# Rows of x loaded and biased beside the first gather pass; the switch stage normalised on ScalarE with a wide argmax; the denominators of the second GAT projection by one transfer

### What does this kernel compute?

```python
h = gcn_conv(layernorm(x), edges, W_conv, b_conv)      # segment sums of gathered rows
x = x + h @ W_lin + b_lin
xf = layernorm(x)
logits = xf @ router_w.T + router_b
idx = argmax(logits, axis=-1)                          # 32 experts, one for each token
x = x + relu(relu(xf @ W1[idx] + b1[idx]) @ W2[idx] + b2[idx])
...
# gat layer 0, then layer 1 on its relu
out = segment_sum(hp[src] * exp(e - emax[dst]) / denom[dst], dst) + bias[0]
h = relu(out)
hp = h @ W[1]; el = hp @ attn_l[1]; er = hp @ attn_r[1]
```

### What was edited?

`SecondGraph`, which runs beside the GCN pass, now also loads the bias vectors, `W_lin` and all of x into `g.tokens`, computes `b_conv @ W_lin + b_lin`, and adds it to one group of x at each of the chunks 38, 42, ... 62, on VectorE. The switch stage loses that load, that setup and the additions on GpSimd. In it the normalised rows come from ScalarE (scale and shift by partition), the sums use four banks instead of two and are issued one group ahead of the turns, and the argmax is five operations over a whole group instead of `max` and `max_index` for each tile. A new function replaces `project` for gat1: one transfer brings partition 0's denominators to a [49, 128] tile, TensorE turns it, VectorE inverts the [128, 49] result once, and the inverse is applied as the scale of the copy out of PSUM; the bias is multiplied by the denominator first, so that the clip can stand before the division.

```diff
+        self.b_conv, self.w_lin, self.b_lin = m.sbuf("b_conv", [P, 1]), m.sbuf("w_lin", [P, D]), m.sbuf("b_lin", [P, D])
+        self.bias_at = {38 + 4 * gi: gi for gi in range(NG)}
...
         sp.dma_start(self.sources, edges[0].rearrange("(p f) -> p f", p=P)).then_inc(self.edges_in, 16)
         sp.dma_start(self.keys[1][:, 0:F].bitcast(I32), edges[1].rearrange("(p f) -> p f", p=P)).then_inc(self.edges_in, 16)
+        with self.nc.allow_non_contiguous_dma(reason="biases by partition"):
+            sp.dma_start(self.b_conv[:, :], self.io["b_conv"].rearrange("(p o) -> p o", o=1)).then_inc(self.bias_in, 16)
+        sp.dma_start(self.w_lin[:, :], self.io["W_lin"]).then_inc(self.bias_in, 16)
+        sp.dma_start(self.b_lin[:, :], self.io["b_lin"].partition_broadcast(P)).then_inc(self.bias_in, 16)
+        x_rows = self.io["x"].rearrange("(t p) d -> p t d", p=P)
+        for gi in range(NG):
+            sp.dma_start(self.g.tokens[:, gi * G:(gi + 1) * G, :], x_rows[:, gi * G:(gi + 1) * G, :]).then_inc(self.x_in[gi], 16)
...
+        if c == 1:
+            dve.wait_ge(self.bias_in, 3 * 16)
+            dve.tensor_scalar(self.b_wide[:, :], self.g.ones[:, :], self.b_conv[:, 0:1], None, ALU.mult).then_inc(self.bias_made, 1)
+        if c == 3:
+            dve.wait_ge(self.bias_made, 2)
+            dve.tensor_tensor(self.b_lin[:, :], self.b_lin[:, :], self.g.bank[4][:, 0:D], ALU.add).then_inc(self.bias_made, 1)
+            dve.wait_ge(self.bias_made, 3)
+        if c in self.bias_at:
+            gi = self.bias_at[c]
+            rows = self.g.tokens[:, gi * G:(gi + 1) * G, :]
+            dve.wait_ge(self.x_in[gi], 16)
+            dve.tensor_tensor(rows, rows, self.b_lin[:, :].unsqueeze(1).broadcast_to([P, G, D]), ALU.add)
...
+        if c == 2:
+            pe.wait_ge(self.bias_made, 1)
+            self.nc.tensor.matmul(self.g.bank[4][:, 0:D], self.b_wide[:, :], self.w_lin[:, :], start=True, stop=True).then_inc(self.bias_made, 1)
...
+def project_second(nc, io, g):
...
+        xt = m.sbuf("xt", [P, 2, 2, G * P])
...
+            @block.sync
+            def _(sp):
+                sp.dma_start(den_rows[:, :], g.acc[0:1, 2, 0:NPAD].rearrange("o (t n) -> o t n", n=P)).then_inc(den_in, 16)
+                for c in (0, 1):
+                    sp.dma_start(bias[:, c:c + 1], io["bias"][0][c * P:(c + 1) * P].rearrange("(p o) -> p o", o=1)).then_inc(bias_in, 16)
+                sp.dma_start(wt[:, :, 0:D], io["W"][1].rearrange("(c p) n -> p c n", p=P)).then_inc(w_in, 16)
+                sp.dma_start(att[:, 0, :], io["attn_l"][1].partition_broadcast(P)).then_inc(w_in, 16)
+                sp.dma_start(att[:, 1, :], io["attn_r"][1].partition_broadcast(P)).then_inc(w_in, 16)
...
+                for gi in range(NG):
+                    sp.wait_ge(taken, gi * G + G)
+                    sp.dma_start(rows[:, gi * G:(gi + 1) * G, :], trow[:, gi % 2]).then_inc(stored[gi % 2], 16)
...
+                pool.memset(trow[:, :, :, OUT:], 0.0).then_inc(cleared, 1)
...
+                def biased(gi):
+                    nodes = slice(gi * G * P, (gi + 1) * G * P)
+                    if gi >= 2:
+                        dve.wait_ge(made, (gi - 1) * G)
+                    for c in (0, 1):
+                        dve.scalar_tensor_tensor(out=xt[:, gi % 2, c, :], in0=g.acc[:, 2, nodes], scalar=bias[:, c:c + 1], in1=g.acc[:, c, nodes],
+                                                 op0=ALU.mult, op1=ALU.add).then_inc(summed, 1)
+
+                dve.wait_ge(bias_in, 32)
+                biased(0)
+                biased(1)
+                dve.wait_ge(w_in, 48)
+                for side in (0, 1):
+                    for c in (0, 1):
+                        dve.tensor_tensor_reduce(out=prod[:, c, :], in0=wt[:, c, 0:D], in1=att[:, side, :], scale=1.0, scalar=0.0,
+                                                 op0=ALU.mult, op1=ALU.add, accum_out=wt[:, c, D + side:D + side + 1])
+                        dve.drain()
+                dve.nop().then_inc(w_done, 1)
+                dve.wait_ge(dens, 1)
+                dve.reciprocal(inv_den[:, :], g.bank[7][:, 0:NT]).then_inc(inverted, 1)
+                for gi in range(2, NG):
+                    biased(gi)
...
+                pe.wait_ge(den_in, 16)
+                nc.tensor.transpose(g.bank[7][:, 0:NT], den_rows[:, :], g.ident[0:NT, 0:NT]).then_inc(dens, 1)
+                pe.wait_ge(w_done, 1)
+                for gi in range(NG):
+                    pe.wait_ge(xt_ready, 2 * gi + 2)
+                    for t in range(G):
+                        n = gi * G + t
+                        if n >= 7:
+                            pe.wait_ge(taken, n - 6)
+                        for c in (0, 1):
+                            last = nc.tensor.matmul(g.bank[n % 7][:, 0:OUT], xt[:, gi % 2, c, t * P:(t + 1) * P], wt[:, c, :], start=c == 0, stop=c == 1)
+                        last.then_inc(made, 1)
...
+                def positive(gi):
+                    for c in (0, 1):
+                        act.wait_ge(summed, 2 * gi + c + 1)
+                        act.activation(xt[:, gi % 2, c, :], xt[:, gi % 2, c, :], ACT.Relu).then_inc(xt_ready, 1)
+
+                act.wait_ge(cleared, 1)
+                positive(0)
+                for gi in range(NG):
+                    if gi + 1 < NG:
+                        positive(gi + 1)
+                    act.wait_ge(inverted, 1)
+                    if gi >= 2:
+                        act.wait_ge(stored[gi % 2], 16 * (gi // 2))
+                    for t in range(G):
+                        act.wait_ge(made, gi * G + t + 1)
+                        act.activation(trow[:, gi % 2, t, 0:OUT], g.bank[(gi * G + t) % 7][:, 0:OUT], ACT.Copy, scale=inv_den[:, gi * G + t:gi * G + t + 1]).then_inc(taken, 1)
...
+    SUM_BANKS = (0, 1, 6, 7)
...
-                pool.wait_ge(setup, 3)
-                for gi in range(NG):
-                    pool.wait_ge(x_in[gi], 16)
-                    v = x[:, gi * G:(gi + 1) * G, :]
-                    pool.tensor_tensor(v, v, blin_all[:, :].unsqueeze(1).broadcast_to([P, G, D]), ALU.add).then_inc(shifted, 1)
...
-                dve.wait_ge(w_in, 16 * 5)
-                dve.tensor_scalar(bconv_wide[:, :], g.ones[:, :], bconv[:, 0:1], None, ALU.mult).then_inc(setup, 1)
-                dve.wait_ge(setup, 2)
-                for c in (0, 1):
-                    dve.tensor_copy(rwt[:, c, :], g.bank[1][:, c * EXPERTS:(c + 1) * EXPERTS])
-                dve.tensor_tensor(blin_all[:, :], blin_all[:, :], g.bank[0][:, 0:D], ALU.add).then_inc(setup, 1)
+                dve.tensor_scalar(rank[:, :], g.iota[:, 0:EXPERTS], -1.0, float(EXPERTS), ALU.mult, ALU.add)
+                ranks = rank[:, :].unsqueeze(1).broadcast_to([P, G, EXPERTS])
 
                 def gcn_added(gi):
-                    dve.wait_ge(shifted, gi + 1)
                     for t in range(G):
                         at = gi * G + t
                         if t % 2 == 0:
                             dve.wait_ge(sum_made, gi * 4 + t // 2 + 1)
-                        ins = dve.scalar_tensor_tensor(out=x[:, at, :], in0=g.bank[t // 2 % 2][:, t % 2 * D:(t % 2 + 1) * D], scalar=g.dinv[:, at:at + 1],
+                        ins = dve.scalar_tensor_tensor(out=x[:, at, :], in0=g.bank[SUM_BANKS[t // 2]][:, t % 2 * D:(t % 2 + 1) * D], scalar=g.dinv[:, at:at + 1],
                                                        in1=x[:, at, :], op0=ALU.mult, op1=ALU.add)
                         if t % 2 or t == G - 1:
                             ins.then_inc(sum_read, 1)
                     dve.drain()
-                    norm.vector(dve, x[:, gi * G:(gi + 1) * G, :], xn[:, gi * G:(gi + 1) * G, :], gi, xn_ready)
+                    for t in range(G):
+                        dve.bn_stats(parts[:, t, :], x[:, gi * G + t, :])
+                    dve.drain()
+                    for t in range(G):
+                        dve.bn_aggr(mv[:, t, :], parts[:, t, :])
+                    dve.drain()
+                    dve.tensor_scalar(var[:, :], mv[:, :, 1], EPS, None, ALU.add).then_inc(var_ready, 1)
+                    if gi == 0:
+                        dve.wait_ge(setup, 1)
+                        for c in (0, 1):
+                            ins = dve.tensor_copy(rwt[:, c, :], g.bank[4][:, c * EXPERTS:(c + 1) * EXPERTS])
+                        ins.then_inc(setup, 1)
+                    dve.drain()
+                    dve.wait_ge(root_ready, gi + 1)
+                    if gi:
+                        dve.wait_ge(xn_ready, gi)
+                    newton(dve, var[:, :], root[:, :], inv[:, :], tmp[:, :])
+                    dve.scalar_tensor_tensor(out=shift[:, :], in0=mv[:, :, 0], scalar=-1.0, in1=inv[:, :], op0=ALU.mult, op1=ALU.mult).then_inc(scale_ready, 1)
 
                 def route(gi):
                     dve.wait_ge(logit_made, gi + 1)
```

(141 more changed lines are left out.)

### Where does the old version spend its time?

One profiled execution on the slowest core, in us unless ns is written; L12 is line 12 of the kernel. 1 busy time (PEld: TensorE's weight loads), 2 busy tenths in 40 slices (PEclk: granted clock), 3 DMA queues, 4 the chain that ended last, 5 costly groups with the idle time before them and its releaser, 6 DMA issues. The chain is left out here.

```text
span 6036.3 us, 89341 instructions
## 1 busy us (share of the span) xinstructions
PE 3735.2 (62%) x20883; PEld 3115.0 (52%) x20883; DVE 3159.7 (52%) x11820; ACT 2374.2 (39%) x8685; POOL 3731.7 (62%) x3910
## 2 busy tenths in 40 slices
PE   4663344344536467777764777777747777777772
PEld 2343333333425367667753666766645555555552
DVE  8835555556633545444454444444545555555557
ACT  4552233232113144444442444444424444444440
POOL 3006777777333477777743777777357777777760
PEclk9966665555658678788887888888758888888885
DMA  2012111112224433333323333333331111111115
GB/s 78 3 59 57 52 52 52 52 52 54 73 82 145 141 107 108 108 107 108 107 66 95 107 107 107 107 107 108 100 91 32 35 35 33 35 35 35 33 31 217
DMA packets 286879, 469.99 MB, mean 78 GB/s; under 512 B 75239, under 2 KB 210168, under 8 KB 284834
## 3 DMA queue, kind: packets, MB, share of 16 engines
q0 software_dynamic: 146016, 302.49, 20.2%
q1 hardware_dynamic: 140355, 161.89, 8.2%
HBM read 373.37 MB, written 90.72 MB: 77 GB/s over the span
## 5 line engine op out<-in xcount | busy, mean ns | idle before, releaser
L888 POOL DMA_INDIRECT gat_rows<-table_gat,g_src_of x1664 | 1581.5, 950 | 705.7 <-issue 483.2
L1261 ACT ACTIVATE g_acc<-bank 128x381 f32 (+2 forms) x3584 | 1337.8, 373 | 66.9 <-issue 5.6
L1189 PE MATMUL bank<-gat_onehot,gat_rows 128*128 128x128 f32 x6656 | 1225.6, 313 | 188.8 <-DVE gat_onehot L1069 148.4
L888 POOL DMA_INDIRECT router_rows<-table_router,g_src_of x1088 | 1061.4, 976 | 352.7 <-issue 320.6
L1189 PEld LDWEIGHTS bank<-gat_onehot,gat_rows 128*128 128x128 f32 x6656 | 1015.2, 219 | 273.2 <-DVE gat_onehot L1069 204.2
L888 POOL DMA_INDIRECT gcn_rows<-table_gcn,g_src_of x832 | 822.2, 988 | 253.4 <-issue 253.4
L1189 PE MATMUL bank<-gcn_onehot,gcn_rows 128*128 128x128 f32 x1664 | 402.2, 429 | 651.0 <-DMA gcn_rows<-table_gcn,g_src_of 607.3
L1189 PEld LDWEIGHTS bank<-gcn_onehot,gcn_rows 128*128 128x128 f32 x1664 | 360.7, 324 | 692.7 <-DMA gcn_rows<-table_gcn,g_src_of 635.4
L1191 PE MATMUL bank<-gat_onehot,g_ones 128*128 128x128 f32 x3328 | 717.9, 301 | 0.0
L1259 ACT ACTIVATE gat_first_col<-bank 128x3 f32<-128x3 f32 x1664 | 283.8, 171 | 1072.5 <-PE bank L1191 841.4
L1069 DVE TENSOR_SCALAR gat_onehot<-g_iota,gat_rel_now,gat_wcol 128x128 f32<-128x128 f32 x1664 | 579.9, 352 | 6.6 <-issue 1.6
(11 more groups left out here) (453 smaller groups left out, 5285.4 us busy)
## 6 DMA issues: line engine op xcount, KB each, us to landing
gat_rows<-table_gat,g_src_of POOLq DMA_INDIRECT x1664
expert_out<-g_acc SPq DMA_DIRECT2D x100, 256.0 KB
router_rows<-table_router,g_src_of POOLq DMA_INDIRECT x1088
mix_outs<-expert_out SPq DMA_DIRECT2D x4, 3584.0 KB
gcn_rows<-table_gcn,g_src_of POOLq DMA_INDIRECT x832
table_gat<-project_gat_trow SPq DMA_DIRECT2D x14, 910.0 KB, 4.2
tokens_in<-sort_blank SPq DMA_DIRECT2D x10, 1024.0 KB
g_acc<-tokens_in SPq DMA_DIRECT2D x40, 256.0 KB, 2.7
```

The costliest lines, as they stand in the source:

```text
L888: pool.indirect_dma_start(rows[:, slot // B, slot % B, :], None, row_ap, bass.IndirectOffsetOnAxis(g.src[:, at:at + 1], 0)).then_inc(gathe ...
L1189: last = nc.tensor.matmul(out[:, k * P:(k + 1) * P], rows[:, b % RING, j, k * P:(k + 1) * P], onehot[:, j % SLOTS, :], start=True, stop=True)
L1261: act.activation(acc[0:ROWS, 0:blocks, bass.ds(at + 1, P - 1)], src[:, :, 1:P], ACT.Copy).then_inc(moved, 1)
```

### How long did it take before?

| what | before |
|---|---|
| median time of 3 runs | 6038.12 us (6038.07 to 6039.64) |
| profiled execution | 6038.33 us, span 6036.3 us |
| busy share of the span | PE 62%, DVE 52%, ACT 39%, POOL 62% |
| gathers of the GCN pass, L888 on POOL, 832 of them | 822.2 us busy, 253.4 us idle before them, put down to issue |
| L1189 in the GCN pass, idle of PE | 651.0 us, of which 607.3 wait for the gathered rows |
| 1560 to 1573 us, switch stage begins | DVE busy 7.67 of 13.00 us, PE 5.06 |
| 1573 to 1594 us | DVE 18.26 of 21.00 us, PE 3.19, POOL 21.00 |
| 1609 to 1702 us, groups 1 to 6 of the switch stage | DVE 72.91 of 93.00 us, PE 62.78, ACT 13.64; granted clock 0.70 |
| 3161 to 3171.7 us, gat1 stage | DVE 8.05 of 10.70 us, PE 0.24, ACT 1.97 |
| 3192 to 3213 us | DVE 15.69 of 21.00 us, PE 15.67, ACT 9.59; granted clock 0.84 |

### What did the forecast say?

GpSimd was taken to pace the first gather pass, VectorE the switch stage before the change, and TensorE gat1 after it. Gains of 38 (switch stage) + 28 (gat1) - 2 (gathers) = 64 us gave 5974 us, range 5956 to 5996.

### Faster or slower?

The edit saved 0.75% of the run time.

The changed kernel takes 5993.66 us (median of 4 runs, 5988.31 to 5995.69) against 6038.09 us before. The ratio is 0.9925, with a 95% interval from 0.9912 to 0.9937: it is 44 us faster. The profiled execution took 5992.31 us, its span is 5990.6 us, 45.7 us less than the 6036.3 of before.

A forecast was written before the change was run, and what follows sets the result against it.

The forecast's parts named there:

- the switch stage: Whole switch stage: 38 us gained, from its start, its six later periods and a tail longer by 1 us.
- the first gather pass: First gather pass, paced by GpSimd: additions and load of x on idle VectorE cost almost nothing, 2 us allowed.
- the start of the stage: Switch stage, group 0: rows normalised near 1579 us instead of about 1599, a gain of 20 us.
- the six later groups: Switch stage after group 0: a shorter period per group gains 19 us over six.
- its tail: End of the switch stage: longer by 1 us.
- The gat1 projection: gat1 stage: reciprocal leaves the chain's head, TensorE sets the pace, end near 3212 instead of 3240 us: 28 us.
- The period of a switch group: Switch stage: period 12.4 us instead of 15.6; VectorE about 11.5, TensorE about 12, ScalarE's way to logits below both.
- The way in which the change could have ended slower: First gather pass: 832 gathers slowed 0.1 us each, 83 us, kernel 6057 us; slower by over 0.2% given 0.02.
- Normalising on ScalarE: Switch stage: VectorE loses 2.35 us of normalising per group; ScalarE takes seven operations of 585 ns.

### Why was the prediction right, and where a step of it failed?

The forecast was 5974 us with a range of 5956 to 5996; 5993.66 us was measured. The direction and the two places of the gain were right, but only 44 of the 64 us came, and the time lies 2.3 us inside the range's upper edge. By the profiled executions the switch stage gave 22.9 us where 38 were forecast, and the first gather pass took 6.5 where 2 were: that is the gap. The 38 were 20 for the start of the stage, 19 for the six later groups and -1 for its tail; up to the first logits 28.2 us were gained, the six later groups lost 5.8, and the tail gained 0.5. So one term had the wrong sign, and that the time still fell into the range is in part luck: the start gave more than was counted.

The main cause of the gain: the projection ahead of the second GAT pass no longer has a reciprocal of 5.75 us for every group at the head of its chain, and the switch stage no longer begins by loading x and adding to it on GpSimd. With the old projection put back alone the kernel took 6019.15 us, and the stretch between the two GAT passes 27.8 us more. With the load and the additions of x put back into the switch stage alone that stage took 161.3 us instead of 137.4, and the kernel 6003.97. The 161.3 us are as long as the stage took before any change (160.3): the normalising on ScalarE, the four banks and the wide argmax together gave nothing, for a reason told below, the order of ScalarE's program. The parts of the new projection (the one transfer of denominators, the late division, the seven banks) were not tried one by one.

- **The gat1 projection, 28 us forecast: right.** The forecast had VectorE at some 2.2 us a group, so that TensorE sets the pace. VectorE's operations take 15.4 us for seven groups, and TensorE goes through its 196 matmuls in 45.5 us without a gap, where it took 68.5 before. The two traces give 28.2 us, and putting the old projection back gave 27.8.
- **The start of the switch stage, 20 us forecast: right for the rows of group 0, and 28.2 up to the first logits.** The first normalising operation came 33.3 us behind the stage's memset and comes at 15.1, 18.2 us earlier; the rows of group 0 are done at 1586.41 instead of 1599.08, 20.6 us nearer to the memset. From there to the first addition of the logits it was 15.6 us and is 8.0, which was not counted. The cause is not only that x came late. While GpSimd added 1792 elements a partition, VectorE's operations of 0.17 us took up to 3.84 us, and moving the normalising to ScalarE does not help against it: with the load and the additions back in place, and the normalising on ScalarE, scale and shift met the same waits. The Trainium skill says on its page "GPSIMD Engine Reference", section "Specifications", that GpSimd shares its SBUF interfaces with VectorE and meets those of its instructions that have two SBUF inputs or a 2-port mode. The trace of the run with the additions back agrees: VectorE's additions with one operand in PSUM kept their 0.40 us while operations with two in SBUF took 3.34 to 3.84.
- **The first gather pass, 2 us forecast: mis-sized.** It took 6.5 us more from first to last gather. A gather that started under one of the seven additions of 2.02 us took 1.73 us instead of 0.95, in one case 2.37; with the additions left out and the loads kept, 4.2 us came back. The load of 6.4 MB beside the gathers cost nothing that can be told from the difference between runs: the pass took 1076.8 us with the loads alone and 1076.9 with neither. The way in which the change could have ended slower, all 832 gathers late by 0.1 us, did not occur: the median gather takes 945 ns, before 944, and only those beside the additions were late.
- **The period of a switch group, 12.4 us forecast, 19 us over six groups: this step failed.** It said that ScalarE's seven operations lengthen the way to the logits but leave it below VectorE and TensorE, so that these two set the period. The period became 16.8 us, and the six groups took 5.8 us more than before. The forecast's work for VectorE, 11.5 us a group, was close (11.0 with the order put right), and the order of ScalarE's program was not looked at. ScalarE's program has the root of the next group between the second and the third copy of this group's turned rows. The root needs the next statistics; VectorE makes them behind its choice of experts for the group before, which needs that group's logits. So choice, sums and statistics, root, copies and the next logits form one loop with no overlap: 3.1 us from the taking of the logits to the sums, 6.4 to the root, then 0.2, 0.9 and 6.2, which is the 16.8 of the trace. Before the change it was 15.1 and 15.6 in turn, and 10.2 for the last group; the forecast had taken 15.6 for all six. With the root alone put behind the four copies the period was 11.4 us, the stage 20.2 us shorter and the kernel took 5960.73 us. The stage was then 43.1 us shorter than before the change, where 38 had been forecast: the order is what was missing from the forecast.
- **The clock was a part of it.** TensorE was idle for 3.8 us ahead of the logits, which then ran at a granted clock of 0.50, the 1.2 GHz level, and took 6.18 us; before, where no such gap stood right ahead of them, the windows view gives 1.00 for them, and they took 3.2 us. In the last group before the change they too took 6.18 us, with TensorE idle for 5.3 us ahead of the turns and 0.5 ahead of the logits: there the longer gap did not stand right ahead of them. With matmuls of no use put into the gap, which filled 1.89 us of it, the logits of four groups took 3.6, 4.1, 5.4 and 4.8 us and the stage 7.3 us less. The Trainium skill's page "TensorE: Matmul & The Clock Gate", section "Part 1: The HAM clock gate", says that the clock follows how busy the engine has lately been; the granted clocks of 0.50 and 1.00 agree.
- **Normalising on ScalarE** was counted as a gain of 2.35 us a group. With it back on VectorE, and the root behind the copies, the period was 13.1 us and the stage 121.3 us, 16.1 us less than as changed. So the move is worth 1.7 us a group with the right order (13.1 to 11.4). The wide argmax, on the same path as the choice of experts, was not tried alone: from the logits' addition to the end of the choice it takes 3.5 us, before 4.4.

### What carries over to other kernels?

When work moves to another engine, write down the order of that engine's program and draw each wait in it; an early operation that needs the next group's data, put ahead of this group's last ones, ties two groups together, and no sum of busy times shows it. A wait of TensorE costs twice where its clock falls with it (the same logits took 6.18 us instead of 3.2), so a loop is to be priced with the clock that the gap leaves. Before an addition is moved under a stage with idle time on VectorE, look at what GpSimd does there: some 4 to 6 us of contention were paid here for some 20 saved.

### What did the runs show of the hardware that was not expected?

- A VectorE operation on 128x7 elements with two operands in SBUF ended only with the GpSimd addition that it met, after 3.84 us instead of 0.17, while additions that read PSUM kept their 0.40 us.
- The other way round, an indirect gather of GpSimd took 1.73 us instead of 0.95 when it started while a VectorE addition of 2.02 us with both operands in SBUF ran; one that had started 0.15 us ahead of the addition kept its 0.95.
- Adding 1.89 us of useless matmuls per group to a stage in which TensorE waited made that stage 7.3 us shorter.
